# Linear attention between two mixtures of experts: small state tiles, matmuls grouped by kind, queries projected a slot earlier

## The chip, the cores and the metric

One core of one Trainium2 chip runs the whole program. The metric is the device time of one execution in microseconds; the kernel before has a median of 2298.66 us over 3 runs (2296.48 to 2299.32).

## What is computed

The input x is 8 batches of 1024 tokens of 256 values, all in fp32. A layer is x + 0.5 ffn(norm x), then x + attention(norm x), then x + 0.5 ffn(norm x). The feed-forward part is a mixture of 8 experts with two experts to a token and a fixed capacity; the change does not touch it. The attention is linear (it has no softmax) and causal, with 16 heads of 16 values:

```
q, k, v = norm(x) @ W{q,k,v}.T + b{q,k,v}      # split into 16 heads of 16
scores  = (q @ k.T) * tril * gamma[head] ** row
out     = (scores @ v) @ Wo.T + bo
```

The decay depends on the query's row alone, so it is multiplied into the queries. Without a softmax the part of the output that comes from earlier chunks needs only a running state, the sum of k.T @ v over them, 16x16 for each head.

## The kernel before, in words

`attention` (L810) works on 64 chunks of 128 tokens, eight to a batch. Four chunks are a block (512 tokens); the block's position of a chunk is t = 0 to 3. Every engine has its own instruction stream; all are written as one `slot` for each chunk (SP L896, GpSimd L955, ScalarE L1030, VectorE L1156, TensorE L1306), repeated eight times for the batch inside a hardware loop over batches, and they meet by semaphores. Each engine runs its stream strictly in the written order, so a wait holds all that stands behind it.

Values are kept as a rounded high part and a low part; the products of the projections, and those of the scores, are made in three matmuls (`three`, L69 to L71). Matmuls of plain fp32 operands (outputs, state, transposes) appear as two instructions in the trace; a transpose as one.

A slot j of TensorE handles several chunks at once. It makes the *scores* of its own chunk (L1254: heads in pairs, 32 rows of the array each, four row tiles side by side, one PSUM bank `ps_w` for each); then the *outputs* of the chunk before (`outputs`, L1259): for each half k of the 256 channels one full-array matmul of the state with the queries (L1268) and eight matmuls of scores with values in column tiles of 32 (L1272), all into `ps_o`. Then come, for the next chunk, the *keys by token* (two transposes into `ps_w[1]`, L1279) and the *values* (into `ps_w[0]`). What stands next depends on t: both *queries* of the next block in t = 0, one half of its *keys* in t = 1 and one in t = 2. Then follow the *result* of the chunk before (its outputs times Wo, into `ps_w[1]`, L1289) and its contribution to the *running state* (two full-array matmuls that add to `ps_st`, L1301). At the end of t = 1 eight transposes (L1214) turn the finished rows of the block before for the next router; t = 2 ends with that router's logits (L162, column tiles), t = 3 with their transposition and eight transposes of the normalised rows two blocks on. Both kinds of turn use `ps_t`, two banks.

VectorE copies two of the four score banks with the causal mask (L1119), masks the running state down to its 16x16 blocks (L1127, all 128x256 values, into `state`), splits off the low parts (L64), adds biases and the residual (L1141), and makes the statistics of rows to come. ScalarE copies the two other score banks (L1012; GpSimd then masks them in place, L952), makes the high parts (L995, L999, L1016), the keys (L1004, L1007), the keys by token (L1020), and normalises rows (L989). GpSimd also makes the low keys (L945). SP issues all transfers: rows in, residuals in, results out (twice: the output and the next table), and in t = 1 the eight DMAs that spread the queries of the next block into a tile with zeros between heads (`qx`, L894), which the scores of that block wait for in t = 0.

The order that matters for the change: TensorE waits ahead of the scores for the residual add two chunks before and for the keys by token; ahead of the outputs for both engines' score copies and for the masked state; ahead of the keys by token for both VectorE score copies.

Of the kernel before, what the change touches and what calls it, by code (L numbers as in the profile page):

```python
# [6 lines left out]
F32 = mybir.dt.float32  # L7
# [29 lines left out]
CH = 128  # L37
NEG = -3.0e38
# [35 lines left out]
def build_constants(nc, c):  # L74

    with ExitStack() as ctx:
# [39 lines left out]
        def _(dve):  # L116
# [6 lines left out]
            nc.vector.tensor_scalar(c["upto"][1][:], tri[:], -1.0, 1.0, ALU.mult, ALU.add)  # L123
            nc.vector.memset(c["ones"][0][:], 1.0)
# [685 lines left out]
def attention(nc, c, acc, bq, bk, bv, bo, table, out):  # L810
    with ExitStack() as ctx:
# [31 lines left out]
        state = several(2, "state", [P, KD, P])  # L843
# [39 lines left out]
        def _(sp):  # L883
# [6 lines left out]
            def expand_queries(b, s):  # L890
                sp.wait_ge(ql_ready, b + 1)
                for h in range(HH):
                    rows = slice(h * HD, (h + 1) * HD)
                    sp.dma_start(qx[s][rows, :, :, h % 2, :].bitcast(F32), q2[rows].bitcast(F32)).then_inc(qx_in[s], 16)  # L894

            def slot(r, j):  # L896
# [7 lines left out]
                if t == 1:  # L904
                    expand_queries(b + 1, 1 - s)
# [17 lines left out]
            expand_queries(0, 0)  # L923
# [9 lines left out]
            sp.wait_ge(qx_in[0], 16 * HH * (B + 1))  # L933
            sp.wait_ge(qx_in[1], 16 * HH * B)

        @block.gpsimd
        def _(pool):
# [17 lines left out]
            def slot(r, j):  # L955
# [4 lines left out]
                if t >= 2:  # L960
                    low_keys(b + 1, 1 - s, t - 2)
# [5 lines left out]
            nc.gpsimd.memset(x2[1][:], 1.0).then_inc(x2_ready, 1)  # L967
            for s in range(2):
                pool.sem_inc(x2_out[s], 32)
# [11 lines left out]
        def _(act):  # L981
# [11 lines left out]
            def turned(b, s):  # L993
                act.wait_ge(x_turned, b + 1)
                nc.scalar.copy(xth[s][:], ps_t[:]).then_inc(xth_ready, 1)  # L995

            def high_queries(b, s):
                act.wait_ge(q_taken, 2 * b + 2)
                nc.scalar.copy(q2[:, 0], qt[s][:]).then_inc(qh_ready, 1)  # L999
# [14 lines left out]
            def heads(q, p):  # L1014
                act.wait_ge(o_done, q + 1)
                nc.scalar.copy(oth[p][:], ps_o[:, 0:KD, :]).then_inc(oth_ready, 1)  # L1016

            def keys_by_token(q, v):
                act.wait_ge(kd_done, q + 1)
                nc.scalar.copy(kd[v][:], ps_w[1][:, 0:D]).then_inc(kd_ready, 1)  # L1020

            def rows3(b):
                act.wait_ge(t3_done, b + 2)
                nc.scalar.copy(xt3[:], ps_t[:]).then_inc(xt3_ready, 1)

            def by_expert(b):
                act.wait_ge(lt_done, b + 2)
                nc.scalar.copy(lt[:], ps_o[:, 2, :]).then_inc(lt_ready, 1)
# [393 lines left out]
```

## Time and profile before

| what | value |
|---|---|
| median of 3 runs | 2298.66 us |
| profiled execution, its own time | 2295.93 us |
| its span | 2294.2 us |
| TensorE busy over the span | 2057.3 us, 90% |
| VectorE, ScalarE, GpSimd busy | 61%, 36%, 53% |
| granted TensorE clock, mean | 0.963 |

The span is the time from the first to the last instruction. A busy time is the sum over an engine's instructions; TensorE's matmuls are pipelined and their ends are modelled, so what a matmul costs is read from one start to the next, not from its length. An idle time is the pause ahead of an instruction, put down to what ended last before it.

### The profile page before, as it was taken

Reading aid. Unit: us, or ns where it says so; the run is one execution under the profiler, and the core shown is the slowest. Engines: PE = TensorE matmul, PEld = TensorE weight load, DVE = VectorE, ACT = ScalarE, POOL = GpSimd, SP = SyncE. Lnnn points to the kernel's source line nnn. Section 1 sums busy time; section 2 is a strip of 40 time slices with the busy share of each in tenths; the row PEclk is TensorE's granted clock in tenths of the full one; section 3 lists DMA queues with packets and bytes.
Section 4 is the critical chain, followed back from the end, with each engine's and each line's share of the span. In section 5 each row is a group of like instructions: output and inputs, shape, how many; then the busy total and the mean of one; then the engine's idle time right before and its main releaser. Section 6 shows DMA issues by size and latency. Waiting matters only on the chain. (4 is left out here: it accounts for less than half of the span.)

```text
span 2294.2 us, 43575 instructions
## 1 busy us (share of the span) xinstructions
PE 2057.3 (90%) x16381; PEld 1796.4 (78%) x16381; DVE 1402.2 (61%) x3053; ACT 831.7 (36%) x1582; POOL 1211.8 (53%) x1058
## 2 busy tenths in 40 slices
PE   5379999999999994789999999459999999999996
PEld 4269999999998993577777777249989999999996
DVE  6856565665656654566666666855665656656655
ACT  4423332332333322444444454332332323323332
POOL 5176666666766665344444544244545444545444
PEclk9789999999999997899999999789999999999998
DMA  7722332433333333344444444432424333334233
GB/s 257 137 69 46 79 82 45 82 51 78 83 46 83 80 48 71 65 102 110 103 98 90 102 110 101 76 66 41 85 43 82 82 46 83 76 53 79 48 78 43
DMA packets 153525, 183.45 MB, mean 80 GB/s; under 512 B 34800, under 2 KB 131312, under 8 KB 153328
## 3 DMA queue, kind: packets, MB, share of 16 engines
q0 software_dynamic: 54272, 70.08, 19.3%
q1 hardware_dynamic: 98240, 102.39, 18.0%
q10 hardware_dynamic: 976, 10.50, 1.4%
q8 instruction: 22, 0.36, 0.1%
q14 instruction: 15, 0.12, 0.0%
HBM read 114.36 MB, written 61.21 MB: 77 GB/s over the span
## 5 line engine op out<-in xcount | busy, mean ns | idle before, releaser
L667 ACT ACTIVATE f_gelu<-f_ps_up 128x512 f32<-128x512 f32 x514 | 307.3, 598 | 974.0 <-PE f_ps_up L71 974.0
L712 DVE CAST f_gh<-f_gelu 128x512 fp32r<-128x512 f32 x514 | 234.0, 455 | 572.8 <-ACT f_gelu L667 569.6
L69 PE MATMUL f_ps_out<-f_wdh,f_gh 128*128 128x256 f32 x2048 | 574.9, 281 | 4.7 <-DVE f_gl L64 4.5
L70 PE MATMUL f_ps_out<-f_wdh,f_gl 128*128 128x256 f32 x2048 | 572.1, 279 | 0.0
L71 PE MATMUL f_ps_out<-f_wdl,f_gh 128*128 128x256 f32 x2048 | 570.6, 279 | 0.0
L69 PE MATMUL f_ps_up<-f_xh,f_wgh 128*128 128x512 f32 x1028 | 412.8, 402 | 5.7 <-DVE f_xl L64 5.7
L69 PEld LDWEIGHTS f_ps_out<-f_wdh,f_gh 128*128 128x128 f32 x2048 | 385.6, 188 | 34.0 <-DVE f_gl L64 11.9
L71 PE MATMUL f_ps_up<-f_xl,f_wgh 128*128 128x512 f32 x1028 | 408.2, 397 | 0.0
L70 PE MATMUL f_ps_up<-f_xh,f_wgl 128*128 128x512 f32 x1028 | 408.1, 397 | 0.0
L70 PEld LDWEIGHTS f_ps_out<-f_wdh,f_gl 128*128 128x128 f32 x2048 | 384.7, 188 | 22.9
L71 PEld LDWEIGHTS f_ps_out<-f_wdl,f_gh 128*128 128x128 f32 x2048 | 385.3, 188 | 0.0
L64 DVE TENSOR_TENSOR f_gl<-f_gelu,f_gh 128x512 fp32r<-128x512 f32 x514 | 363.1, 706 | 17.7
L952 POOL TENSOR_TENSOR a_ss<-a_ss,causal 128x512 f32<-128x512 f32 x130 | 163.9, 1283 | 225.9 <-ACT a_ss L1012 225.9
L656 POOL DMA_INDIRECT after_moe<-f_rows,f_idx_acc x128 | 218.8, 1710 | 56.2 <-issue 29.2
L656 POOL DMA_INDIRECT out_rows<-f_rows,f_idx_acc x128 | 210.4, 1644 | 56.7 <-issue 29.3
L71 PEld LDWEIGHTS f_ps_up<-f_xl,f_wgh 128*128 128x128 f32 x1028 | 193.8, 188 | 46.5
L69 PEld LDWEIGHTS f_ps_up<-f_xh,f_wgh 128*128 128x128 f32 x1028 | 193.9, 189 | 30.7 <-DVE f_xl L64 6.5
L70 PEld LDWEIGHTS f_ps_up<-f_xh,f_wgl 128*128 128x128 f32 x1028 | 194.4, 189 | 23.6
L619 POOL DMA_INDIRECT f_xg<-dispatch_rows,f_idx_row x128 | 134.0, 1047 | 57.7 <-issue 29.9
L619 POOL DMA_INDIRECT f_xg<-in_x,f_idx_row x128 | 127.3, 995 | 57.0 <-issue 29.3
L619 POOL DMA_INDIRECT f_xg<-token_gates,f_idx_row x128 | 132.3, 1034 | 40.4 <-issue 40.4
L652 POOL COPY f_idx_acc<-f_slot_acc 128x4 int32 x64 | 15.7, 245 | 212.6 <-DVE f_rows L707 212.2
(232 smaller groups left out, 3144.4 us busy)
## 6 DMA issues: line engine op xcount, KB each, us to landing
f_wg_raw<-in_w_gate SPq DMA_DIRECT2D x18, 1024.0 KB, 5.0
f_wd_raw<-in_w_down SPq DMA_DIRECT2D x18, 1024.0 KB, 8.5
a_qx<-a_q SPq DMA_DIRECT2D x136, 128.0 KB, 4.3
a_xb<-after_moe SPq DMA_DIRECT2D x20, 512.0 KB, 3.8
a_xr<-after_moe SPq DMA_DIRECT2D x18, 512.0 KB, 5.8
r_x<-in_x SPq DMA_DIRECT2D x16, 512.0 KB, 9.2
out_rows<-a_x SPq DMA_DIRECT2D x16, 512.0 KB, 3.0
dispatch_rows<-a_x SPq DMA_DIRECT2D x16, 512.0 KB, 5.2
```

The lines of the kernel that those rows point to most:

```text
L64: return nc.vector.tensor_tensor(out, full, high.bitcast(F32), ALU.subtract)
L69: nc.tensor.matmul(out, ah, bh, start=first, stop=False)
L70: nc.tensor.matmul(out, al, bh, start=False, stop=False)
L71: return nc.tensor.matmul(out, ah, bl, start=False, stop=final)
L619: nc.gpsimd.indirect_dma_start(xg[s][:, t, cols], None, source, bass.IndirectOffsetOnAxis(ap=idx, axis=0)).then_inc(gathered[s], 16)
L652: nc.gpsimd.tensor_copy(idx_acc[:], slot_acc[:, bass.ds(n * TPB, TPB)]).then_inc(idx_set, 1)
L656: nc.gpsimd.indirect_dma_start(acc, bass.IndirectOffsetOnAxis(ap=idx_acc[:, t:t + 1], axis=0), rows[s][:, t, :], None, compute_op=ALU.add) ...
L667: nc.scalar.activation(g[s][:], ps_up[s][:], ACT.Gelu).then_inc(g_ready, 1)
L712: nc.vector.tensor_copy(gh[s][:], g[s][:]).then_inc(gh_ready, 1)
L952: nc.gpsimd.tensor_tensor(heads, heads, c["causal"][:].unsqueeze(1).to_broadcast([P, 2 * KD, CH]), ALU.mult).then_inc(masked, 1)
```

## The change

Seven edits, all in `attention` (and one small constant mask):

1. The running state is kept as the 32x32 blocks on the diagonal (two heads each) instead of 128x128 with zeros. Adding to it takes eight matmuls of 32 output columns in column tiles (16 instructions); using it takes eight 32x32 tiles (16 instructions), the four of a half in different rows and different columns of the array.
2. The outputs are split: first all matmuls of scores with values of a chunk (`outputs_within`), then all of the state with queries (`outputs_before`), then at once the running state of that chunk, which stood at the end of the slot.
3. Keys by token, result and the two small logits products have a bank of their own, `ps_r`. The wait for the residual add moves from ahead of the scores to ahead of the keys by token; the wait for VectorE's score copy from ahead of the keys by token to ahead of the values, and it asks for the first of the two copies.
4. Both turns are made by halves of a block, one half in each slot, and `ps_t` shrinks to one bank. The copies on ScalarE and the splits on VectorE are halved with them.
5. Queries are projected one half in t = 0 and one in t = 1; their high and low parts and the DMAs that spread them follow by halves, in t = 1 and t = 2: sixteen DMAs of half the size for a block.
6. The logits move between the turn and the values of t = 2, their transposition into t = 3; the copy of the logits goes from VectorE to ScalarE.
7. The slots of ScalarE and VectorE are reordered to match: keys by token ahead of the heads, the root of the variances at the start of t = 0, the masked state behind the score copies.

```diff
...
-        state = several(2, "state", [P, KD, P])
+        state = several(2, "state", [P, KD, PAIR])
...
-        ps_t = ps("ps_t", [P, KD, BLK])
+        ps_t = ps("ps_t", [P, KD, 2, P])
         ps_w = [ps(f"ps_w{i}", [P, BLK]) for i in range(NSUB)]
-        ps_o = ps("ps_o", [P, 4, CH])
-        ps_st = ps("ps_st", [P, KD, P])
+        ps_r = ps("ps_r", [P, BLK])
+        ps_o = ps("ps_o", [P, KD, CH])
+        ps_st = ps("ps_st", [P, KD, PAIR])
...
-            def expand_queries(b, s):
-                sp.wait_ge(ql_ready, b + 1)
+            def expand_queries(b, s, k):
+                sp.wait_ge(ql_ready, 2 * b + k + 1)
                 for h in range(HH):
                     rows = slice(h * HD, (h + 1) * HD)
-                    sp.dma_start(qx[s][rows, :, :, h % 2, :].bitcast(F32), q2[rows].bitcast(F32)).then_inc(qx_in[s], 16)
+                    sp.dma_start(qx[s][rows, :, k, h % 2, :].bitcast(F32), q2[rows, :, k].bitcast(F32)).then_inc(qx_in[s], 16)
...
-                if t == 1:
-                    expand_queries(b + 1, 1 - s)
+                if t in (1, 2):
+                    expand_queries(b + 1, 1 - s, t - 1)
...
             def slot(r, j, first=False):
                 q, b, s, t = place(r, j)
                 if t == 0:
-                    turned(b + 1, 1 - s)
+                    root(b + 2)
+                if t in (1, 2):
+                    high_queries(b + 1, 1 - s, t - 1)
+                scores(q, j % 2)
+                keys_by_token(q + 1, (j + 1) % NV)
+                if t < 2 and not first:
+                    rows3(b - 1, t)
+                if t >= 2:
+                    turned(b + 2, s, t - 2)
                 if t == 3:
-                    by_expert(b - 1)
-                scores(q, j % 2)
+                    logits_out(b - 1)
                 if not first:
                     heads(q - 1, (j - 1) % 2)
-                keys_by_token(q + 1, (j + 1) % NV)
-                if t == 0:
-                    high_queries(b + 1, 1 - s)
-                    root(b + 2)
-                if t == 1:
-                    keys(b + 1, 1 - s, 0)
-                    normalised(b + 2, s, 0)
                 if t == 2:
-                    rows3(b - 1)
-                    keys(b + 1, 1 - s, 1)
-                if t == 3:
-                    normalised(b + 2, s, 1)
+                    by_expert(b - 1)
+                if t in (1, 2):
+                    keys(b + 1, 1 - s, t - 1)
+                if t in (0, 2):
+                    normalised(b + 2, s, t // 2)
...
-                nc.vector.tensor_tensor(state[i % 2][:], ps_st[:], c["head_mask"][:].unsqueeze(1).to_broadcast([P, KD, P]),
+                nc.vector.tensor_tensor(state[i % 2][:], ps_st[:], c["pair_mask"][:].unsqueeze(1).to_broadcast([P, KD, PAIR]),
...
             def slot(ch, r, j, first=False):
                 q, b, s, t = place(r, j)
-                if t == 1:
-                    roots_in(ch, b + 2)
-                if j >= 2 and not first:
-                    running_state(r, j - 2)
                 scores(q, j % 2)
-                if t == 0:
-                    turned(b + 1, 1 - s)
+                if t in (1, 2):
+                    low_queries(b + 1, 1 - s, t - 1)
+                if j <= NR - 1 and not first:
+                    running_state(r, j - 1)
+                if t >= 2:
+                    turned(b + 2, s, t - 2)
                 if not first:
                     heads(q - 1, (j - 1) % 2)
                 values(q + 1, (j + 1) % NV)
                 if t == 0:
-                    queries(b + 1, 1 - s)
-                if t == 1:
-                    low_queries(b + 1, 1 - s)
+                    roots_in(ch, b + 2)
+                if t in (0, 1):
+                    queries(b + 1, 1 - s, t)
                 if not first:
                     projected(ch, r, j - 1)
                 if t == 2:
                     statistics_in(1 - s, turns(r, j // TPB + 3))
                 if t == 3:
                     variances_in(ch, 1 - s, turns(r, j // TPB + 3))
-                    logits_out(b - 1)
...
+            def turn_rows(b, half):
+                pe.wait_ge(xn_ready, 2 * b + half + 1)
+                turn(xn, half).then_inc(x_turned, 1)
...
-                pe.wait_ge(kd_ready, q + 1)
                 if not first:
-                    pe.wait_ge(x2_ready, q)
+                    pe.wait_ge(ss_act, 2 * q)
                 if t == 0:
                     pe.wait_ge(kl_ready, 2 * b + 2)
-                    pe.wait_ge(qx_in[s], 16 * HH * turns(r, j // TPB))
-                if t == 1:
-                    pe.wait_ge(q_taken, 2 * b + 4)
+                    pe.wait_ge(qx_in[s], 16 * HH * KD * turns(r, j // TPB))
+                if t in (1, 2):
+                    pe.wait_ge(q_taken, 2 * b + 2 + t)
...
-            def outputs(r, i):
+            def outputs_before(r, i):
 
                 q, b, s, t = place(r, i)
+                for k in range(KD):
+                    for g in range(NSUB):
+                        rows = slice(32 * g, 32 * g + 32)
+                        last = nc.tensor.matmul(ps_o[rows, k, :], state[(i - 1) % 2][rows, k, :],
+                                                qt[s][rows, k, t * CH:(t + 1) * CH], start=False, stop=(k == KD - 1),
+                                                skip_group_check=True)
+                last.then_inc(o_done, 1)
+
+            def outputs_within(r, i):
+
+                q = NR * r + i
                 pe.wait_ge(ss_dve, 2 * q + 2)
                 pe.wait_ge(masked, 2 * q + 2)
                 if i > 0:
                     pe.wait_ge(st_ready, (NR - 1) * r + i)
                 for k in range(KD):
-                    if i > 0:
-                        nc.tensor.matmul(ps_o[:, k, :], state[(i - 1) % 2][:, k, :], qt[s][:, k, t * CH:(t + 1) * CH],
-                                         start=True, stop=False, skip_group_check=True)
                     for odd in range(2):
                         for g in range(NSUB):
                             last = nc.tensor.matmul(ps_o[32 * g:32 * g + 32, k, :],
                                                     vx[i % NV][:, 4 * k + g, 2 * odd:2 * odd + 2, :], ss[i % 2][:, g, k, odd, :],
-                                                    start=(i == 0 and odd == 0), stop=(odd == 1), skip_group_check=True)
-                last.then_inc(o_done, 1)
+                                                    start=(k + odd == 0), stop=(i == 0 and k == KD - 1 and odd == 1),
+                                                    skip_group_check=True)
+                if i == 0:
+                    last.then_inc(o_done, 1)
...
                 for k in range(KD):
-                    last = nc.tensor.matmul(ps_st[:, k, :], kd[v][:, k * P:(k + 1) * P], vx[v][:, 4 * k:4 * k + 4, 0:4:3, :],
-                                            start=(i == 0 and k == 0), stop=(i == NR - 2 and k == KD - 1),
-                                            skip_group_check=True)
+                    for g in range(NSUB):
+                        rows = slice(32 * g, 32 * g + 32)
+                        last = nc.tensor.matmul(ps_st[rows, k, :], kd[v][:, k * P + 32 * g:k * P + 32 * g + 32],
+                                                vx[v][:, 4 * k + g, 0:4:3, :], start=(i == 0 and k == 0),
+                                                stop=(i == NR - 2 and k == KD - 1), skip_group_check=True)
                 last.then_inc(st_done, 1)
 
             def slot(r, j, first=False):
                 q, b, s, t = place(r, j)
                 nxt = (j + 1) // TPB % 2
                 scores(r, j, first)
+
                 if not first:
-                    if t == 3:
-                        pe.wait_ge(lt_ready, b + 1)
-                    if t == 0:
-                        pe.wait_ge(lg_ready, b)
-                    outputs(r, j - 1)
-                pe.wait_ge(ss_dve, 2 * q + 2)
+                    outputs_within(r, j - 1)
+                    if j >= 2:
+                        outputs_before(r, j - 1)
+                    if j <= NR - 1:
+                        running_state(j - 1)
+                pe.wait_ge(kd_ready, q + 1)
+                if not first:
+                    pe.wait_ge(x2_ready, q)
                 if t == 3:
                     pe.wait_ge(kt_ready, 2 * b + 4)
                 keys_by_token(nxt, (j + 1) % TPB, (j + 1) % NV)
+                if t < 2 and not first:
+                    if t == 0:
+                        pe.wait_ge(xtl_ready, 2 * b + 4)
+                    else:
+                        pe.wait_ge(xt3_ready, 2 * b + 1)
+                    turn_rows3(b - 1, 1 - s, t)
+                if first:
+                    pe.wait_ge(xtl_ready, 4)
+                if t == 2:
+                    pe.wait_ge(xt3_ready, 2 * b + 2)
+                    turn_rows(b + 2, 0)
+                if t == 3:
+                    pe.wait_ge(xtl_ready, 2 * b + 5)
+                    turn_rows(b + 2, 1)
+                    pe.wait_ge(kd_ready, q + 2)
+                    nc.tensor.transpose(ps_r[:, D:D + P], lt[:], c["ident"][:]).then_inc(lg_done, 1)
+
+                if t == 2:
+                    pe.wait_ge(kd_ready, q + 2)
+                    logits_by_expert(nc, c["wgc"], ps_r[:, D:D + P], xt3).then_inc(lt_done, 1)
+
+                pe.wait_ge(ss_dve, 2 * q + 1)
                 values(nxt, (j + 1) % TPB)
-                if t == 0:
-                    pe.wait_ge(xtl_ready, b + 2)
-                    for k in range(KD):
-                        pe.wait_ge(ss_act, 2 * q + k + 1)
-                        queries(1 - s, k)
-                if t in (1, 2):
-                    pe.wait_ge(ss_act, 2 * q + t)
-                    keys(1 - s, t - 1)
+                if t in (0, 1):
+                    pe.wait_ge(ss_act, 2 * q + 1 + t)
+                    queries(1 - s, t)
+                if t == 1:
+                    keys(1 - s, 0)
+                if t == 2:
+                    pe.wait_ge(ss_act, 2 * q + 2)
+                    keys(1 - s, 1)
                 if not first:
+                    if t == 2:
+                        pe.wait_ge(lt_ready, b + 1)
+                    if t == 3:
+                        pe.wait_ge(lg_ready, b + 1)
                     result(q - 1, (j - 1) % 2)
-                    if j <= NR - 1:
-                        running_state(j - 1)
-                if t == 1:
-                    pe.wait_ge(x2_ready, TPB * b + 1)
-                    turn(x2[1 - s]).then_inc(t3_done, 1)
-                if t == 2:
-                    pe.wait_ge(xt3_ready, b + 1)
-                    logits_by_expert(nc, c["wgc"], ps_o[:, 2, :], xt3).then_inc(lt_done, 1)
-                if t == 3:
-                    nc.tensor.transpose(ps_o[:, 3, :], lt[:], c["ident"][:]).then_inc(lg_done, 1)
-                    turn_rows(b + 2)
...
```

## Rows read from the trace of the kernel before

**Rows 1.** Busy time by stretch: PE, PEld, DVE, ACT, POOL, granted clock, DMA share, GB/s.
```profile
905.00:948.00 43.00, 18.48 (x96) 14.85 (x96) 18.10 (x42) 12.92 (x23) 14.19 (x12) 0.65 0.38 95
948.00:1444.50 496.50, 453.13 (x5840) 370.07 (x5840) 319.03 (x772) 239.87 (x464) 239.29 (x176) 1.00 0.42 98
```

**Rows 2.** Waits of TensorE, 948 to 1444.5: us in total, times, longest.
```profile
PE a_ps_o L1268 <- DVE a_state L1127: 26.2, 40, 1.1
PE a_ps_w L1279 <- DVE a_ss L1119: 10.0, 8, 2.2
PE a_ps_w L1254 <- DVE a_x L1141: 7.2, 16, 0.8
```

**Rows 3.** TensorE in order of time, one slot of t = 2: start, length, what.
```profile
1111.34 0.61 PE L1301 MATMUL a_ps_st<-a_vx,a_kd 128*128 128x128 f32 x4
1111.78 1.04 PE L1214 MATMUL a_ps_t<-ident,a_x 128*128 128x128 f32 x8
1112.75 0.39 PE L1254 MATMUL a_ps_w<-a_qx,a_kh 32*128 32x256 f32 x4
...
1113.66 0.49 PE L1268 MATMUL a_ps_o<-a_qt,a_state 128*128 128x128 f32 x2
1114.08 0.64 PE L1272 MATMUL a_ps_o<-a_ss,a_vx 128*32 128x128 f32 x16
...
1115.65 0.44 PE L1279 MATMUL a_ps_w<-ident,a_kt 128*128 128x128 f32 x2
...
1116.63 0.39 PE L69 MATMUL a_ps_w<-a_xth,wkh 128*128 128x512 f32 x1
...
1118.03 0.28 PE L69 MATMUL a_ps_w<-woh,a_oth 128*128 128x256 f32 x1
...
1118.74 0.61 PE L1301 MATMUL a_ps_st<-a_vx,a_kd 128*128 128x128 f32 x4
1119.28 0.65 PE L162 MATMUL a_ps_o<-a_xt,wgc 128*32 128x128 f32 x16
1119.85 0.39 PE L1254 MATMUL a_ps_w<-a_qx,a_kh 32*128 32x256 f32 x4
```

**Rows 4.** TensorE in order of time, first chunks of two batches.
```profile
1135.69 0.39 PE L1254 MATMUL a_ps_w<-a_qx,a_kh 32*128 32x256 f32 x4 [0.61 <-DVE a_x L1141]
...
1136.60 1.08 PE L1272 MATMUL a_ps_o<-a_ss,a_vx 128*32 128x128 f32 x32
...
1197.60 0.39 PE L1254 MATMUL a_ps_w<-a_qx,a_kh 32*128 32x256 f32 x4 [0.61 <-DVE a_x L1141]
```

**Rows 5.** Lines by shape, 948 to 1444.5: busy us, mean ns, idle before.
```profile
L1119 DVE TENSOR_TENSOR a_ss<-a_ps_w,causal 128x512 f32<-128x512 f32 x128 | 82.1, 683 | 8.9 <-PE a_ps_w L1254 8.8
L1012 ACT COPY a_ss<-a_ps_w 128x512 f32<-128x512 f32 x128 | 68.8, 589 | 27.1 <-PE a_ps_w L1254 27.1
...
L64 DVE TENSOR_TENSOR a_otl<-a_ps_o,a_oth 128x256 fp32r<-128x256 f32 x64 | 27.1, 424 | 55.3 <-ACT a_oth L1016 55.3
...
L1102 DVE SCALAR_TENSOR_TENSOR a_qt<-a_ps_w,a_bq_c,decay 128x512 f32<-128x512 f32 x32 | 24.0, 751 | 26.1 <-PE a_ps_w L71 26.1
L1020 ACT COPY a_kd<-a_ps_w 128x256 f32<-128x256 f32 x64 | 23.9, 373 | 10.3 <-PE a_ps_w L1279 10.3
...
L64 DVE TENSOR_TENSOR a_xtl<-a_ps_t,a_xth 128x1024 fp32r<-128x1024 f32 x16 | 19.4, 1215 | 0.0
```

**Rows 6.** VectorE in order of time, from the residual add of t = 3.
```profile
1125.31 0.42 DVE L1141 TENSOR_TENSOR a_x<-a_ps_w,a_xr 128x256 f32<-128x256 f32 x1 [0.49 <-PE a_ps_w L71]
...
1127.72 0.17 DVE L1083 TENSOR_SCALAR a_sd<-a_mv 128x4 f32<-128x4 f32 x1
```

**Rows 7.** Query expansions: SP in the loop, TensorE ahead of it, issues 1000 to 1400.
```profile
1141.60 5.50 SPq L894 DMA_DIRECT2D a_qx<-a_q  x8
938.65 0.59 PE L1254 MATMUL a_ps_w<-a_qx,a_kh 32*128 32x256 f32 x4 [8.03 <-DMA a_qx<-a_q]
a_qx<-a_q SPq DMA_DIRECT2D x104, 128.0 KB, 4.3
```

More of the change, by code:

```diff
@@ L37 @@
 CH = 128
+PAIR = 2 * HD
 NEG = -3.0e38
@@ L1055, in _ @@
                 normalised(0, 0, half)
-            turned(0, 0)
+            for half in range(2):
+                turned(0, 0, half)
             root(1)
@@ L1059, in _ @@
                 normalised(1, 1, half)
-            high_queries(0, 0)
+            for k in range(KD):
+                high_queries(0, 0, k)
             for k in range(KD):
                 keys(0, 0, k)
+            for half in range(2):
+                turned(1, 1, half)
             keys_by_token(0, 0)
@@ L1185, in _ @@
                     roots_in(ch, 0)
-            turned(0, 0)
+            for half in range(2):
+                turned(0, 0, half)
             roots_in(ch, 1)
             dve.wait_ge(b_in, 16 * 4)
-            queries(0, 0)
-            low_queries(0, 0)
+            for k in range(KD):
+                queries(0, 0, k)
+            for k in range(KD):
+                low_queries(0, 0, k)
+            for half in range(2):
+                turned(1, 1, half)
             statistics_in(0, 2)
@@ L1210, in _, with turn, turn_rows3 @@
         def _(pe):
-            def turn(src):
+            def turn(src, half):
                 for k in range(KD):
-                    for t in range(TPB):
-                        last = nc.tensor.transpose(ps_t[:, k, t * P:(t + 1) * P], src[:, t, k * P:(k + 1) * P],
+                    for t in range(2):
+                        last = nc.tensor.transpose(ps_t[:, k, t, :], src[:, 2 * half + t, k * P:(k + 1) * P],
                                                    c["ident"][:])
                 return last
-            def turn_rows(b):
-                pe.wait_ge(xn_ready, 2 * b + 2)
-                turn(xn).then_inc(x_turned, 1)
+            def turn_rows(b, half):
+                pe.wait_ge(xn_ready, 2 * b + half + 1)
+                turn(xn, half).then_inc(x_turned, 1)
+            def turn_rows3(b, s, half):
+                pe.wait_ge(x2_ready, TPB * b + 3 + 2 * half)
+                turn(x2[s], half).then_inc(t3_done, 1)
             def project(name, k, s, bank):
@@ L1292, in result @@
                 for k in range(KD):
-                    last = three(nc, ps_w[1][:, 0:D], oth[p][:, k, :], otl[p][:, k, :],
+                    last = three(nc, ps_r[:, 0:D], oth[p][:, k, :], otl[p][:, k, :],
                                  w_hi["o"][:, k, :], w_lo["o"][:, k, :], k == 0, k == KD - 1)
@@ L1343, in _ @@
-            turn_rows(0)
-            pe.wait_ge(xtl_ready, 1)
+            for half in range(2):
+                if half == 1:
+                    pe.wait_ge(xtl_ready, 1)
+                turn_rows(0, half)
+            pe.wait_ge(xtl_ready, 2)
             for k in range(KD):
@@ L1349, in _ @@
                 keys(0, k)
-            turn_rows(1)
+            for half in range(2):
+                if half == 1:
+                    pe.wait_ge(xtl_ready, 3)
+                turn_rows(1, half)
             pe.wait_ge(kt_ready, 2)
@@ L1357, in _ @@
                     slot(r, j)
[L1358 to L1361 removed]
+            pe.wait_ge(xt3_ready, 2 * NB + 1)
+            turn_rows3(NB - 1, 1, 1)
+            pe.wait_ge(xt3_ready, 2 * NB + 2)
+            logits_by_expert(nc, c["wgc"], ps_r[:, D:D + P], xt3).then_inc(lt_done, 1)
             pe.wait_ge(lt_ready, NB + 1)
[L1363 removed]
+            nc.tensor.transpose(ps_r[:, D:D + P], lt[:], c["ident"][:]).then_inc(lg_done, 1)
 def macaron(nc, x, wqt, bq, wkt, bk, wvt, bv, wot, bo, gamma, wg, w_gate, w_down, out):
```

87 lines of the change are left out of this document (44 added, 43 removed).

## The prediction

> **What bounds the kernel now.** I read the stages first, then the waits of the changed one, then its order of time. The attention loop is [rows 1]: eight batches in the stretch from 948 us, 496.5 us, with TensorE busy for 453 of them at the full clock (granted 1.00, the 2.4 GHz level); the reader sees that no other engine is busy for more than 65% there, and that the 43 us ahead of it, the attention's start, hold only 18.5 us of TensorE. The stages around it (two mixtures of experts) are not touched. The chain of waits of the whole program ends in the second mixture, which can't start before the last attention chunk is out, so what the loop saves comes off the end.
>
> TensorE idles in the loop for three reasons [rows 2]: 26.2 us for VectorE's masked state (it waits in 40 of 64 slots), 10.0 us ahead of the key transposes for VectorE's score copy, 7.2 us ahead of the scores for the residual add. That is 43.4 us, 5.4 us of a batch. A batch takes 61.9 us (1135.69 to 1197.60, [rows 4]), so 56.5 us of it is matmul work. VectorE is at 319 and ScalarE at 240 of 496 us [rows 1]: they matter by order, not by sum.
>
> **Prices from one slot** (t = 2, [rows 3]; start to start, us). Scores 0.91. State and outputs 1.99, made of two halves, in each of which the two full-array instructions of the state take 0.42 and sixteen column-tile instructions with the change of tile shape 0.57. Key transposes and values 0.98. One projection (six matmuls of 512 columns) 1.40. Result 0.71. Running state 0.44 ahead of a full-array matmul, 0.54 ahead of the logits, which are column tiles. Logits with the way back to row tiles 0.57. Eight transposes 0.97. From these: one full-array fp32 instruction of 128 columns is 0.44/4 = 0.11; a column-tile one is (1.08 - 0.28)/31 = 0.026 (the 32 in a row less the length of one, [rows 4]); a change out of column tiles costs 0.57 - 16 x 0.026 = 0.15; the way back from full array to row tiles 0.97 - 8 x 0.11 = 0.09.
>
> **The change on TensorE.** (a) The outputs within a chunk become one run: 32 x 0.026 + 0.15 = 0.98. (b) The state's part: four 32x32 tiles on the diagonal for each half, 16 instructions of 128 columns. The trace has no such tile. If the four run side by side as the column tiles do, they take 16 x 0.026 + 0.15 = 0.57; if they run one after another, at 0.11, 1.76 + 0.15. I take 0.57, because both kinds of partial tile in the trace, rows (scores) and columns (outputs), do run side by side. (c) The running state becomes 16 instructions of 32 columns: 0.25 if a quarter of the columns costs a quarter, 0.57 if an instruction can't be shorter than 0.026, 0.99 at twice that. I take 0.57, the row's rate. (d) Transposes are cut into halves: 0.44 in each slot instead of 0.97 in two. (e) Queries move from both in t = 0 to one in t = 0 and one in t = 1, beside the first keys. (f) Logits move between full-array matmuls: 0.10 + 16 x 0.026 + 0.15 = 0.67.
>
> Scores, within, before, running state, key transposes with values, half a turn, result with the way back (0.80) sum to 0.91 + 0.98 + 0.57 + 0.57 + 0.98 + 0.44 + 0.80 = 5.25. With the rest of each slot: t = 0, 6.65; t = 1, 8.05; t = 2, 7.32; t = 3, 5.36 (the small transpose is 0.11). A block is 27.38, a batch 54.76; the first chunk has no state to read and the last writes none, so 53.6 against 56.5 now.
>
> **Which waits go.** The running state is now issued behind the outputs of its own slot and read a slot later, some 4 us after VectorE has masked it: the 26.2 us go. The residual wait moves behind the outputs, three matmul groups later than now, where VectorE's add (0.4 us after the last result matmul) is long done: the 7.2 us go. The score-copy wait moves from ahead of the key transposes to ahead of the values and asks for one of the two copies: the 10.0 us go. For that the shared bank of keys by token and result gets a tile of its own (ps_r), paid for by a smaller transpose tile.
>
> **Which waits come.** In t = 3 TensorE has only 5.36 us of work, and the result matmul hangs on a chain. Counted from the slot's start: the running state ends at 3.03, the key transposes land at 3.4; ScalarE copies the keys (0.37) to 3.8, then the new half of the transposed rows (a 128x512 copy, 0.59) to 4.45, then the heads; VectorE takes the low half of the rows (half of 1.215, with its fixed part nearer the 0.68 of a 128x512 operation) to 5.2, and only behind it the low half of the heads, to 5.57 [rows 5]. TensorE is there at 3.03 + 0.98 + 0.44 + 0.11 and some 0.15 of waiting for the copied keys, 4.7: 0.85 us of wait in each block. Behind the waiting result stand the next scores; nobody else waits. In t = 0 VectorE starts late: its add, statistics and variances behind the last result take 2.58 us [rows 6]; then come scores, state, heads, values, roots and the query copy (0.75). TensorE issues the last query matmul by 5.85 (3.03 + 0.98 + 0.44 + 1.40), it lands at 6.05, the copy ends at 6.8, and the next scores write the same bank: TensorE, ready at 6.65, waits to 6.86, 0.2 us. In the last slot of a batch the missing running state (0.57) buys 0.1 only, as the same VectorE chain holds it: 0.45 back. ScalarE's root of the variances now stands ahead of its score copies in t = 0 and holds them to 2.9 us after the start; GpSimd's mask then ends near 5.9, and the next outputs ask for it at 7.8: covered.
>
> A batch is then 53.6 + 2 x (0.85 + 0.2) + 0.45 = 56.2 us; 61.9 - 56.2 = 5.7, eight times 45.7.
>
> **SP's queue.** Each block now issues sixteen query expansions of half the size, eight in t = 1 and eight in t = 2. Eight take 5.5 us to issue now [rows 7]. The second eight can start at about 3.1 us into t = 2 (scores and the low half on VectorE), end their issue at 8.6 and land 4.3 later, at 12.9; the scores that need them stand 7.3 + 6.2 = 13.5 after that slot's start. Covered, by only 0.6 us. Nothing else is behind them but the load of rows two blocks on. Ahead of the loop there is no cover: TensorE waits 8.03 us there [rows 7]. The halves let the first expansion start some 2 us earlier, and sixteen issues take between 5.5 (half each) and 11.0 us: between 2 us less and 3.4 us more. I take 1 us more.
>
> Costed at nothing: the mask product of the state on a quarter of the columns and the logits copy that goes from VectorE to ScalarE (hidden by VectorE's wait for the heads and by its low half of the rows; uncovered, at most a 256-wide copy's 0.37 [rows 5] in each of 16 blocks, 6 us), the small mask built at the start and the extra memset on GpSimd (under the wait for the first rows). The end of the stage hangs on the last residual load of SP, not on the logits, so the shorter tail of transposes buys nothing.
>
> Sum against the profiled execution's own 2295.93 us (span 2294.2): 2295.93 - 45.7 + 1 = 2251. That execution is 2.7 us under the median of the runs, 2298.66, so I forecast 2254 us.
>
> **Rivals.** (1) Tiles one after another: slower. The 32x32 tiles sit in different rows of the array and write one PSUM tile (ps_o), in four groups of partitions. In the trace, row tiles write four different banks (the scores, [rows 3]) and column tiles share one, so the mixed case is not shown. If they serialise, the state's part is 16 x 0.11 instead of 16 x 0.026: 1.34 us in each of 56 slots, 75 us, so 2329. It turns to no gain where one instruction costs 0.026 + 45/(56 x 16) = 0.076. The Trainium skill (TensorEngine Tiling (Array Packing), Restrictions and Gotchas) says that different row tiles cannot access the same PSUM bank at the same time; by that rule this rival is the outcome. Its page PSUM — Partial Sum Buffer (PSUM bank collisions raise a hardware error) limits this to one bank and one group of 32 partitions, and there the tiles of this change never meet. No row here decides between the two. (2) The small tiles have a floor: if an instruction of either new kind costs 0.052, the state's part and the running state take 0.42 more each, 5.9 us a batch, 47 in all: 2301, no change. The 0.026 is shown for 128 columns in column tiles only, which speaks for this rival; the 24 row-tile instructions of the scores, of 256 columns, take 0.91 with their change of shape, 0.038 each [rows 3], which speaks against it. (3) All waits vanish and the running state costs its quarter: 53.6 - 7 x 0.32 = 51.4 a batch would be 84 us; with its waits alone gone, 53.6, it is 66 us: 2233. VectorE's order in t = 3 speaks against. (4) The expansions come late by more than their 0.6 us: 2 us in each of 16 blocks would be 32 us, 2286.
>
> **Chances.** Forecast 55%; rival 1 12%; rival 2 and partial cases of it 14%; rival 3 10%; rival 4 9%. Between rival 3 and rivals 2 and 4 lies some 80%: the range is 2233 to 2293, the forecast's own 2242 to 2270. About 0.2% (4.6 us) is what a measurement can tell: faster 0.81 (the forecast, 3, 4 and half of 2's 14%, its partial cases), same 0.05 and slower 0.14 (rival 1 and the last 2 of 2's).
>
> **What would show it.** In the changed trace: no idle of TensorE on the masked state; start to start of the state's tiles, 16 in 0.57; running state 0.57; slots of 6.9, 8.05, 7.3 and 6.2 us; idle ahead of the result in t = 3, released by VectorE's low heads; a batch of 56.2. The prediction is wrong if the sixteen tiles take over 1.2 us, if TensorE waits for the expansions inside the loop, or if a batch takes over 59 us.

## The result and the profile after

The changed kernel takes 2294.19 us (median of 19 runs, 2290.03 to 2302.17) against 2298.66 us (19 runs): a ratio of 0.9982, 95% interval 0.9976 to 0.9989. That is faster by 4.5 us, just at the edge of what a measurement tells; the forecast was 2254, with a range of 2233 to 2293.

Stretches of the changed kernel, the columns as in [rows 1]; the second line answers to that group's second:

```profile
905.00:948.00 43.00, 20.62 (x159) 16.36 (x159) 19.65 (x48) 16.43 (x31) 14.89 (x14) 0.66 0.41 94
948.00:1444.50 496.50, 445.61 (x7106) 364.11 (x7103) 307.09 (x782) 236.92 (x523) 250.94 (x175) 0.95 0.44 101
```

The granted clock of the loop has fallen from 1.00 to 0.95. TensorE's waits in the loop, which answer to [rows 2] (us in total, times, longest):

```profile
PE a_ps_w L1276 <- issue: 21.5, 7, 3.4
PE a_ps_r L70 <- issue: 11.2, 16, 0.7
PE a_ps_st L1335 <- issue: 9.9, 7, 2.5
PE a_ps_w L1276 <- ACT a_kt L1010: 5.3, 32, 0.2
PE a_ps_w L1276 <- DVE a_qt L1121: 3.1, 9, 0.8
```

All three waits of [rows 2] are gone, as forecast. Three of the new ones have no releaser: the profile says "issue", time in which the engine waited for nothing that it shows. The one that comes 16 times is the wait for the result in t = 3 that the prediction has; the other two come seven times each. Seven is the number of jumps back in a loop of eight batches. This is one of them, in order of time (the first scores of a batch are L1276, the outputs within a chunk L1302, the running state L1335):

```profile
1001.02 0.34 PE L70 MATMUL a_ps_r<-woh,a_oth 128*128 128x256 f32 x1
...
1001.67 0.28 PE L72 MATMUL a_ps_r<-wol,a_oth 128*128 128x256 f32 x1
1004.83 0.39 PE L1276 MATMUL a_ps_w<-a_qx,a_kh 32*128 32x256 f32 x4 [2.88 <-issue]
...
1005.83 1.94 PE L1302 MATMUL a_ps_o<-a_ss,a_vx 128*32 128x128 f32 x32
1007.54 0.42 PE L1335 MATMUL a_ps_st<-a_vx,a_kd 128*32 128x32 f32 x11
1009.68 0.33 PE L1335 MATMUL a_ps_st<-a_vx,a_kd 128*32 128x32 f32 x5 [1.73 <-issue]
```

The last result of a batch starts at 1001.67, the next scores 3.16 us later; the 32 outputs then take 1.94 us instead of 1.08 [rows 4], as the clock has gone to its lower level; and in the middle of sixteen equal matmuls TensorE stops again, for 1.73 us, where no semaphore is waited for. From 1008 to 1016 us the clock granted is 0.50 to 0.52:

```profile
1008.00:1012.00 4.00, 2.31 (x15) 2.25 (x15) 0.65 (x2) 0.85 (x2) 2.77 (x2) 0.50 0.62 131
1012.00:1016.00 4.00, 4.00 (x13) 3.29 (x13) 1.45 (x3) 0.38 (x2) 1.15 (x1) 0.52 0.50 75
1016.00:1061.00 45.00, 42.56 (x735) 34.51 (x733) 28.92 (x74) 23.89 (x52) 23.79 (x17) 1.00 0.43 95
```

Away from the jumps a batch takes about what was forecast. The first batch goes from 945.90 to 1004.83; without the pause at its end that is 56.05 us, against 56.2 in the prediction and 61.9 before [rows 4]. (The first scores of a batch also wait for VectorE's copy of the queries, and the pause hides that wait; with it, in e1 below, a batch takes 56.5 to 56.7 us.) A part of one slot of t = 3 later on:

```profile
1117.95 1.08 PE L1302 MATMUL a_ps_o<-a_ss,a_vx 128*32 128x128 f32 x32
1118.96 0.64 PE L1287 MATMUL a_ps_o<-a_qt,a_state 32*32 32x128 f32 x16
1119.53 0.33 PE L1335 MATMUL a_ps_st<-a_vx,a_kd 128*32 128x32 f32 x16
1119.79 0.44 PE L1311 MATMUL a_ps_r<-ident,a_kt 128*128 128x128 f32 x2
```

One more difference to the kernel before is on the line of the instruction queue (packets, MB, share), of the kernel before and of the changed one; each packet brings 16,384 bytes of instructions:

```profile
q8 instruction: 22, 0.36, 0.1%
```

```profile
q8 instruction: 87, 1.43, 0.3%
```

Between 948 and 1448 us there are 6 such packets before and 70 in the changed kernel. Those of the changed kernel are spread over every batch, about nine to each.

### The profile page after: what moved, and what is told of

Same layout as the page of the kernel before. It is cut to its first block and busy times, and to the rows that moved or that the text cites. A ratio compares the mean times of both kernels' runs of the same rounds, so it can differ in the third digit from the quotient of the medians.

```text
span 2295.5 us, 46711 instructions
## 1 busy us (share of the span) xinstructions
PE 2055.4 (90%) x17715; PEld 1793.3 (78%) x17715; DVE 1395.9 (61%) x3073; ACT 832.5 (36%) x1651; POOL 1219.9 (53%) x1059
## 5 line engine op out<-in xcount | busy, mean ns | idle before, releaser
L714 DVE CAST f_gh<-f_gelu 128x512 fp32r<-128x512 f32 x514 | 241.5, 470 | 570.7 <-ACT f_gelu L669 567.4
L65 DVE TENSOR_TENSOR f_gl<-f_gelu,f_gh 128x512 fp32r<-128x512 f32 x514 | 357.5, 696 | 17.7
L956 POOL TENSOR_TENSOR a_ss<-a_ss,causal 128x512 f32<-128x512 f32 x130 | 178.0, 1390 | 227.7 <-ACT a_ss L1018 227.7
L658 POOL DMA_INDIRECT after_moe<-f_rows,f_idx_acc x128 | 218.0, 1703 | 56.2 <-issue 29.3
```

What stands on the lines that cost most here:

```text
L65: return nc.vector.tensor_tensor(out, full, high.bitcast(F32), ALU.subtract)
L658: nc.gpsimd.indirect_dma_start(acc, bass.IndirectOffsetOnAxis(ap=idx_acc[:, t:t + 1], axis=0), rows[s][:, t, :], None, compute_op=ALU.add) ...
L714: nc.vector.tensor_copy(gh[s][:], g[s][:]).then_inc(gh_ready, 1)
L956: nc.gpsimd.tensor_tensor(heads, heads, c["causal"][:].unsqueeze(1).to_broadcast([P, 2 * KD, CH]), ALU.mult).then_inc(masked, 1)
```

## The experiments

How many instructions TensorE's loop body holds is counted in the built programs: each weight load and each matmul as the trace shows them, and the register, wait and branch instructions between. Before: 730 matmuls a batch (5840 / 8, [rows 1]), as many weight loads, 67 others, 1527. Changed: 898, 898 and 89, 1885.

**Theory F** (instructions): the longer body no longer stays with the engine, and each jump back waits for instructions to be fetched. **Rivals:** D, a wait for data that the profile fails to name; C, the small tiles lower the clock.

**e1_unrolled**: no jump on TensorE.

```diff
-            with pe.Fori(0, B) as r:
+            for r in range(B):
                 for j in range(1, NR + 1):
                     slot(r, j)
```

> The changed kernel with TensorE's hardware loop over batches written out eight times (same matmuls, same waits, no jump back; the other engines keep their loops). Theory F (instructions): the loop body of the change no longer stays with the engine, so each jump back waits for instructions that have to be fetched again, and the clock falls in that pause. Without the jump the 3 us idle at a batch's first scores and the 1 to 2.5 us idle inside the running state behind it go, the granted clock is 1.00 in the loop, a batch takes 56 us as its first one does now, and the run about 2250 us. Rival D (data): the pause at the batch's first scores is a wait for another engine's result that the profile doesn't name; then it stays, and the run stays near 2294. Rival C (clock): the small state tiles themselves lower the clock; then the pauses may go but the clock stays near 0.95.

Measured: 2250.66 us, ratio 0.979 (0.9774 to 0.9806). The loop of this kernel, its waits of TensorE and its clock:

```profile
PE a_ps_r L70 <- issue: 11.5, 16, 0.7
PE a_ps_w L1276 <- DVE a_qt L1121: 7.4, 16, 0.9
PE a_ps_w L1276 <- ACT a_kt L1010: 5.3, 32, 0.2
```

```profile
945.00:1395.00 450.00, 425.15 (x7167) 348.21 (x7167) 317.79 (x784) 237.53 (x523) 248.06 (x174) 1.00 0.48 111
```

Both pauses are gone, and the clock is 1.00 with every small tile in place: D and C fall. The jumps cost 2294.19 - 2250.66 = 43.5 us by the medians, 6.2 each. In the two profiled executions (2297.18 and 2249.70) it is 47.5 us, 6.8 each: 3.07 (21.5 / 7) and 1.41 (9.9 / 7) of pause. The remaining 2.3 I put down to the lower clock behind the pauses; no run shows that part by itself.

**e2_full_state** and **e3_full_update**: fewer instructions, the same order. In e2 both matmuls of the state are full-array ones, in e3 only its update.

```diff
-                    for g in range(NSUB):
-                        rows = slice(32 * g, 32 * g + 32)
-                        last = nc.tensor.matmul(ps_st[rows, k, :], ...
+                    last = nc.tensor.matmul(ps_st[:, k, :], kd[v][:, k * P:(k + 1) * P], vx[v][:, 4 * k:4 * k + 4, 0:4:3, :],
...
-                    for g in range(NSUB):            # e2 alone; e3 reads state[rows, k, rows]
-                        rows = slice(32 * g, 32 * g + 32)
-                        last = nc.tensor.matmul(ps_o[rows, k, :], state[(i - 1) % 2][rows, k, :], ...
+                    last = nc.tensor.matmul(ps_o[:, k, :], state[(i - 1) % 2][:, k, :], qt[s][:, k, t * CH:(t + 1) * CH], ...
```

> The changed kernel with the state back as 128x128 with zeros, two full-array matmuls to read it and two to add to it; order, halves, banks and waits of the change stay. TensorE's loop body has 168 instructions fewer for each of the two, 1549 instead of 1885 (before: 1527). Theory F: the pauses at the jump go as they are absent before, packets of the instruction queue are about 22 as before instead of 87, a batch takes 56 to 57 us and the run 2250 to 2258. Rival D: the pauses stay, 2290 to 2300. Rival C: clock back to 1.00 but the pauses stay, about 2275.

> The changed kernel with only the update of the state back at two full-array matmuls; the state is still read by 32x32 tiles. TensorE's loop body is 1717 instructions. Theory F: this lies between a body that stays (1527) and one that doesn't (1885), so it is either free of the pauses at about 2252 us, with some 22 packets on the instruction queue, or has them at about 2290 with over 80; nothing in between. Rival C: the clock stays near 0.95, since the 32x32 tiles are still there. Rival D: the pauses stay.

Measured: e2 2255.21 us, ratio 0.9811 (0.9794 to 0.9827), no pause, 22 packets; e3 2297.08 us, 0.999 (0.9981 to 1.0), with the pauses at the scores of seven batches (21.4 us) and 86 packets. So 1549 instructions stay and 1717 don't. Against e1, e2 shows what the small tiles themselves are worth in this order: 4.5 us. The rest of what e1 gains comes from the new order, its halves and its moved waits: e2, with the full-array state, is 44 us under the kernel before of its own series (2299.26).

**e9_probe2** and **e9_probe4**: e2 with the first two or four of the seven reads by tiles (`if i > 2` or `if i > 4` the full-array matmul, else the four tiles). One run of each.

> Where the loop body stops staying: the variant with the full state, in which the first two of the seven reads of the state in a batch are made by 32x32 tiles. TensorE's loop body has 1597 instructions, between 1549 (no pauses) and 1717 (pauses). Theory F: all or nothing, 22 packets and about 2255 us, or over 80 and about 2295.

> The same with the first four of the seven reads by tiles: 1645 instructions. If the probe with 1597 has the pauses this one has them too; if it has not, this one narrows the bound from 1597 to 1717.

Measured: 2255.68 and 2259.93 us, 23 packets and no pause in either. The bound lies between 1645 and 1717 instructions for this code where it lies now; whether it moves with the place at which the body starts wasn't tried.

**e5_padded**: a longer body in the old kernel, without a matmul more.

```diff
                 values(nxt, (j + 1) % TPB)
+                for _ in range(44):
+                    pe.wait_ge(zeroed, 1)
...
+                for _ in range(44):
+                    pe.wait_ge(zeroed, 1)
                 if not first:
                     result(q - 1, (j - 1) % 2)
```

> The kernel before with 352 instructions more in TensorE's loop body that only wait for a semaphore that is long there (44 in each slot): 1879 instructions, no matmul added or moved. Theory F: pauses of some 3 us at each jump back appear in this kernel too, with over 80 packets on the instruction queue, the clock falls behind them, and the run is 40 to 60 us longer than before plus what the waits themselves cost. Rivals D and C: no pause at the jump, 22 packets; only the waits' own cost.

Measured: 2496.99 us, ratio 1.0852; 91 packets, and pauses of up to 4.6 us at the first scores of a batch. So the length alone brings the fetches back. The pauses it doesn't show by itself: 44 of the added waits stand ahead of each result, so they also keep the instruction stream of TensorE from running ahead at the end of a batch, which e4 and e12 below show to matter. The time is of no use: the added waits themselves hold TensorE wherever they stand (84.3 us at the projections and results behind them, from 940 to 1450 us alone).

**e4_tiles_alone**: the small tiles in the old order (the first edit of the change, none of the others).

```diff
-                    if i > 0:
-                        nc.tensor.matmul(ps_o[:, k, :], state[(i - 1) % 2][:, k, :], ...
                     for odd in range(2):
                         ...
+                    if i > 0:
+                        for g in range(NSUB):
+                            rows = slice(32 * g, 32 * g + 32)
+                            last = nc.tensor.matmul(ps_o[rows, k, :], state[(i - 1) % 2][rows, k, :], ...
```

> The kernel before with one part of the change alone: the state as 32x32 diagonal blocks, read and updated by small tiles; order, banks, turns and queries stay as before (within a half of the outputs the state's matmuls now stand behind the others). TensorE's loop body has 1863 instructions. Theory F (instructions): over 80 packets on the instruction queue, pauses of some 3 us at each of the seven jumps and a lower clock behind them, about 45 us; the small tiles give some 0.2 us a slot back, 10 us in all, so about 2330 us, slower than before. Without F it would be about 2288.

Measured: 2281.16 us, ratio 0.9923 (0.9906 to 0.9939). **Here theory F, as I had put it, failed.** The kernel has 87 packets, so it does fetch its body anew in each batch, but TensorE doesn't pause at the jump; it waits 0.61 us for the residual add, as the kernel before does [rows 4]. The tiles alone make the kernel before 17.5 us faster, and it ends up 13 us under the whole change:

```profile
q8 instruction: 87, 1.43, 0.3%
```

```profile
1009.05 0.28 PE L70 MATMUL a_ps_w<-woh,a_oth 128*128 128x256 f32 x1
...
1010.53 0.39 PE L1256 MATMUL a_ps_w<-a_qx,a_kh 32*128 32x256 f32 x4 [0.61 <-DVE a_x L1143]
```

**Theory L** (lead): the sequencer reaches the jump while the array still works off queued matmuls, and the fetch runs in that time. The old order ends a batch with twelve query matmuls and the result, and the result's wait, for VectorE's low heads, is long over: in e4 they end at 1006.23, the result starts at 1009.05. In the changed kernel they end at 1000.84 and the result starts at 1001.02, so its sequencer (which takes in the instructions ahead of the array) can't be far ahead. VectorE, first e4, then the changed kernel:

```profile
1005.81 0.42 DVE L65 TENSOR_TENSOR a_otl<-a_ps_o,a_oth 128x256 fp32r<-128x256 f32 x1
```

```profile
1000.42 0.42 DVE L65 TENSOR_TENSOR a_otl<-a_ps_o,a_oth 128x256 fp32r<-128x256 f32 x1 [1.08 <-ACT a_oth L1022]
```

The packets of the instruction queue show the lead in the trace. At this jump of both kernels a packet starts 1.3 us behind the low heads, the last thing that the sequencer waits for. In e4 that is at 1007.53, with six of the twelve query matmuls and the whole result still to start; the packet is in at 1008.56, before the result starts, and the next scores start at 1010.53. In the changed kernel it is at 1002.11, when the last result matmul (1001.67) has already started; it is in at 1003.03, and TensorE stands idle until 1004.83. At each of the seven jumps the first scores start 1.7 to 2.1 us behind the end of that packet, in both kernels. The second pause has a packet ahead of it too, from 1007.30 to 1008.26.

**e11_before_late_jump** and **e12_tiles_late_jump** take the lead away, from the kernel before and from e4, by the same wait:

```diff
                 for j in range(1, NR + 1):
                     slot(r, j)
+                pe.wait_ge(y_done, NR * r + NR)
```

> The tiles in the old order fetch their loop body again at each jump (87 packets) and show no pause, so fetching alone isn't the price. Theory L (lead): TensorE's sequencer reaches the jump while the array still works off what is queued; with the twelve query matmuls and the result at the end of the old body it has some 3 us of lead, which hide the fetch, while the changed order holds it at the result's wait until shortly before the array gets there. This run is the control: the kernel before with one wait more at the end of TensorE's loop body, for the last result matmul itself, so that the jump is taken with no lead. Its body (1527 instructions) stays, so nothing is to be fetched: 2299 to 2306 us, 22 packets, no pause of microseconds. If a late jump costs 3 us whatever the body, 2330 and more.

> The same wait at the end of the loop body of the tiles in the old order (1863 instructions, fetched again at each jump, 2281 us). Theory L: without the lead the pause of some 3 us or more appears at the first scores of seven batches, with a lower clock behind it: 2310 to 2330 us. Rival: the old order has no pause for another reason (the wait for the residual add at the same place, say, or where its body lies in the instruction lines); then 2281 to 2288.

Measured: e11 2295.2 us, 0.9982 (0.9973 to 0.9992), 22 packets, no pause; e12 2314.95 us, 1.0068 (1.0051 to 1.0085). The waits and the jump of e12:

```profile
PE a_ps_w L1256 <- issue: 31.7, 7, 4.8
```

```profile
1009.92 0.28 PE L72 MATMUL a_ps_w<-wol,a_oth 128*128 128x256 f32 x1
1015.04 0.58 PE L1256 MATMUL a_ps_w<-a_qx,a_kh 32*128 32x256 f32 x4 [4.84 <-issue]
```

A late jump costs nothing where the body stays (e11) and 33.8 us where it is fetched (2314.95 against 2281.16): seven pauses of 4.5 us. In e12 the packet at the jump starts at 1012.22, behind the last result matmul, as in the changed kernel. It takes both, a body that doesn't stay and a jump without lead. The changed order itself was not run with its lead given back. Why e11 is 3.7 us faster than the kernel before of its series (2298.92) wasn't looked into.

**e10_before_unrolled**: the edit of e1 on the kernel before.

> The kernel before with TensorE's loop over batches written out eight times, nothing else. Control to the unrolled change: the body before (1527 instructions) already stays with the engine, so by theory F there is nothing to gain, 2295 to 2300 us. If writing the loop out were itself the gain (a jump costs, whatever the body), this would be some 45 us faster.

Measured: 2297.01 us, 0.9993 (0.9984 to 1.0003): writing the loop out is no gain in itself.

**e7_heads_first_unrolled** and **e8_heads_first_full_state**: on e1 and on e2, the heads ahead of the turned rows.

```diff
 # ScalarE
+                if not first:
+                    heads(q - 1, (j - 1) % 2)
                 if t < 2 and not first:
                     rows3(b - 1, t)
                 if t >= 2:
                     turned(b + 2, s, t - 2)
...
 # VectorE
-                if t >= 2:
-                    turned(b + 2, s, t - 2)
                 if not first:
                     heads(q - 1, (j - 1) % 2)
                 values(q + 1, (j + 1) % NV)
+                if t >= 2:
+                    turned(b + 2, s, t - 2)
```

> The unrolled change with ScalarE's heads ahead of its copies of the turned rows, and VectorE's low heads and values ahead of its low half of the rows. The 0.70 us idle ahead of the result matmul in each t = 3 (16 times, 11.5 us) is put down to that order; without it the low heads are done at 4.6 us of the slot, when TensorE gets there, so the idle goes and the run is 8 to 11 us faster than the unrolled change: about 2241. Rival: the idle moves to the next scores, as VectorE has the same sum of work in t = 3 and TensorE then meets it there; 2249.

> The same reordering of heads on the variant with the full 128x128 state and TensorE's loop kept: 8 to 11 us faster than that variant's 2255, about 2246; by the rival 2254.

Measured: 2241.85 us, 0.9754 (0.9738 to 0.977), and 2245.31 us, 0.9771 (0.9755 to 0.9788): 8.8 and 9.9 us faster than e1 and e2. The 0.70 us of each t = 3 are gone. Part of the rival came true: in e7 TensorE now meets GpSimd's low keys ahead of the scores, which VectorE and ScalarE had hidden:

```profile
PE a_ps_w L1276 <- POOL a_kl L949: 9.5, 16, 0.7
```

e7 is the fastest kernel here, 2.5% under the kernel before.

## Why the prediction was wrong

The step that failed is a term that the sum doesn't have: the jump back of TensorE's loop, put at nothing without a reason. I priced every added instruction by its time on the array and none by its place in the loop: 168 more matmuls a batch (898 against 730) and as many weight loads. They make the body too long to stay, and the order that the change gives the last slot of a batch leaves no lead at the jump. Measured, the term is 43.5 us (e1), nearly all of the 44.7 us that the sum had promised. With the jumps taken away the forecast of 2254 meets 2250.66, so closely by luck, as two errors cancel: a batch took 56.6 us instead of 56.2, 3 us over eight, and the loop began 3 us earlier than forecast.

Step by step, from the trace away from the jumps:

- Waits that go: right, all three of [rows 2].
- Outputs within a chunk: 1.01 us (1117.95 to 1118.96), 0.98 forecast. The state's tiles: 0.57 (1118.96 to 1119.53), as forecast, so the rival of tiles one after another falls: the four tiles of a group start within 0.02 us of each other, with 0.27 us on record for each, all into one PSUM tile. Of the two pages of the Trainium skill that the prediction names here, the trace agrees with PSUM — Partial Sum Buffer (PSUM bank collisions raise a hardware error), which limits the clash to one bank and one group of 32 partitions, and not with TensorEngine Tiling (Array Packing), Restrictions and Gotchas; the measurement decides.
- Running state: 0.26 (1119.53 to 1119.79). I had taken 0.57; the lower end of my range, 0.25, where a quarter of the columns costs a quarter, was the right one.
- The wait for the result in t = 3: 0.70 us, 16 times, 0.85 forecast. The profile names no releaser for it, but VectorE's low heads end at 1122.34 and the result starts at 1122.45, and e7 shows it to be the order of heads and turned rows that I had named.
- The wait for the query copy: 0.2 forecast; 7.4 us in 16 (e1), 0.46 each. Missed altogether: the scores of t = 2 and t = 3 wait 0.17 us for ScalarE to copy the keys out of the bank that they write, 32 times, 5.3 us. Half a turn took 0.62 us in t = 3 (1120.07 to 1120.69), and as much in t = 2, where I had 0.44. The shorter running state paid for most of this.
- Ahead of the loop: the sixteen issues take 10.3 us, near the upper end of my 5.5 to 11.0, so half the size is hardly quicker to issue (0.64 us each, 0.69 before), and the scores that wait for them start 0.3 us later than before (938.65, [rows 7]), where I took 1 later:

```profile
926.56 10.31 SPq L897 DMA_DIRECT2D a_qx<-a_q  x16
938.96 0.59 PE L1276 MATMUL a_ps_w<-a_qx,a_kh 32*128 32x256 f32 x4 [5.60 <-DMA a_qx<-a_q]
```

The 2 us come behind that: from these scores to the first ones of the loop it is 6.9 us (to 945.90) instead of 9.3 (to 947.95). This slot now projects one half of the queries instead of two, 1.4 us, and a wait of 1.4 us for VectorE's score copy shrinks to 0.3. My sum hadn't looked there. Inside the loop no wait for the expansions shows.
- My list of what would show the prediction wrong had a batch over 59 us in it, and the batches behind a jump take 61.7 to 64.6 us, but it had no cause that would lead there.

The Trainium skill has figures that bear on this and that I hadn't weighed (Advanced Engine Details and Errata, ISA Cache): TensorE's instruction cache holds 128 KB, in lines of 16 KB or 256 instructions. The size of a line agrees with the trace, where each of the 87 packets has 16,384 bytes. An estimate from the page's figures is that 2048 instructions fit, which would let the changed body of 1885 stay; here a body of 1717 doesn't and one of 1645 does, and the measurement decides.

## What to carry to other kernels

Count the instructions of a hardware loop's body before splitting matmuls into small tiles: a body that was just short enough can stop staying with the engine, and nothing in the price of the tiles says so. In a profile look for "issue" pauses that come once for each jump, for a granted clock that falls behind them, and for the packets of the instruction queue. Where the body can't be shortened, write the loop out or end it with work whose waits are long over, so that the fetch runs beside the array.

## What the runs showed of the hardware

- A loop body of TensorE of up to 1645 instructions (e9_probe4) runs all its iterations with 22 or 23 packets on the instruction queue; from 1717 on (e3) there are 86 to 91, some nine more for each of seven jumps.
- The pause at a jump taken without lead is 3 to 5 us (3.07 on average in the changed kernel, 4.5 in e12), and there is none in e4, which fetches as much. The packet at the jump takes about 1 us, and TensorE's next matmul starts 1.7 to 2.1 us behind its end. In e4 all of this but the last 0.61 us lies beside queued matmuls, and the kernel before waits as long there for the residual add; e11 and e12 show that taking the lead away costs 33.8 us with a fetched body and nothing with one that stays.
- Four 32x32 tiles in different rows and columns of the array, writing one PSUM tile, run side by side: sixteen instructions in 0.57 us, where full-array ones of 128 columns take 0.11 each [rows 3].
- Code without a jump (e1) is fetched while it runs: 74 packets and no pause.
- After a pause of about 3 us with TensorE idle, the clock granted is the lower level (0.50 to 0.52 until 1016 us in the stretch above), and it comes back while TensorE is working again.
